# A decoder layer on one core: one opening stage in place of two, the first pair's norms and cross attention batch by batch, all steps laid anew

### Which function is being tuned?

```python
def attn(x):                                   # x: 16 x 256 x 128
    q, k, v = x @ Wq.T, x @ Wk.T * scale, x @ Wv.T
    p = softmax(where(causal, q_h @ k_h.T, -inf))      # 16 heads of 8
    return (layernorm(p @ v_h) * gamma + beta) @ Wo.T
def xattn(c, q):                               # c: 16 x 64 x 128
    p = softmax((q @ Wq.T + bq) @ (c @ Wk.T).T / sqrt(128))
    return (p @ (c @ Wv.T + bv)) @ Wo.T + bo
def ffn(x):
    g = entmax15(x @ Wr + br)                  # 8 gates, those under 1e-9 are 0
    y = relu(x @ W1[e] + b1[e]) @ W2[e] + b2[e]        # 128 -> 512 -> 128
    return sum_e g[:, e] * y[e]
x = x + attn(layernorm(x)); x = x + xattn(ctx, layernorm(x)); x = x + ffn(layernorm(x))
```

### What does the change do?

Five things change.

1. **One opening phase.** FIRST_Z and FIRST_A become one table FIRST, in which the Z part and whole A part of pair 0 and the Z part of pair 1 stand in one order; pair 1's steps have higher numbers (T1, Q, K, V 1, MAX 12 to 23, MT 2 and 3, SC 16 to 19). The operations on every tile are the same as before. Pair 1's transposed rows go to a tile of their own, `uT`.
2. **Batch by batch.** In that phase the steps SA, NA, TA, WO, T2, XS, PT, XO and T3 exist twice, each on two of the four tiles, as two chains with semaphores "a" and "b" (SA 0 to 2 and 3 to 5, TA 0 and 1, and so on). Every one of them has half the instructions or half the columns; POOL's four small operations per norm have the same number per half.
3. **keep_clock.** FILL is now keyed by step and number and sums to 105 matmuls, against 48.
4. **The tables of the other phases** (Z, A, X, G) have new numbers. All feed-forward chunks stand as they were, other steps move by up to some three slots, and K, GT, T2's neighbours and others change buffers. POOL's and SP's orders change in a few places: YM2 and YM3 go ahead of SA0 and SA1, and SC0's mask ahead of SA2.
5. In the opening w1r 0 to 3 stand together and early on ACT and POOL, and w2L stands on SP right behind MT1.

```diff
 Z_STEPS = [
-    Step("Q", 0, "t", pe=14.01, act=14.01, dve=13.03),
-    Step("K", 0, "m", pe=14.02, act=14.02, dve=13.04, sp=2.5),
+    Step("Q", 0, "t", pe=17.01, act=16.01, dve=17.01),
+    Step("K", 0, "s", pe=17.51, act=18.01, dve=18.01, sp=1.25),
...
-FILL = {("T1", 0): 4, "T1": 2, "TA": 2, "T2": 2, "T3": 2, "PT": 1, "XS": 1, "BT": 1, "MT": 1, "MAX": 1, "cT": 1}
+FILL = {("MAX", 0): 2, ("MAX", 1): 2, ("MAX", 2): 2, ("MAX", 5): 2, ("MAX", 6): 2, ("MAX", 9): 3, ("MAX", 13): 3, ("MAX", 14): 1, ("MAX", 16): 5, ("MAX", 19): 4, ("MAX", 22): 3, ("MAX", 23): 4, ("MT", 0): 1, ("MT", 1): 1, ("MT", 3): 4, ("PT", 1): 1, ("PV", 1): 1, ("PV", 3): 1, ("PV", 6): 2, ("PV", 7): 1, ("SC", 0): 1, ("SC", 2): 5, ("SC", 4): 3, ("SC", 5): 1, ("SC", 8): 1, ("SC", 11): 2, ("SC", 16): 2, ("SC", 17): 2, ("SC", 18): 2, ("SC", 19): 5, ("T1", 0): 2, ("T2", 0): 2, ("T2", 1): 2, ("T3", 0): 1, ("XO", 1): 1, ("bias", 0): 1, ("cT", 0): 5, ("gwo", 0): 5, ("kp", 0): 3, ("vp", 0): 2, ("w1", 0): 2, ("w1", 6): 2, ("w1", 7): 1, ("xwk", 0): 3, ("xwv", 0): 4}
+PER = {"T1": 1, "Q": 1, "K": 1, "V": 1, "MAX": 12, "MT": 2, "SC": 16}
...
-    KINDS = [("Z", "W"), ("A", "Z"), ("X", "A", "Z"), ("X", "A", "Z", "G"), ("X", "A", "G"), ("X", "G"), ("G",)]
-    LOOP, ROUNDS = 3, NP - 3
+    KINDS = [("W", "A", "Z"), ("X", "A", "Z"), ("X", "A", "Z", "G"), ("X", "A", "G"), ("X", "G"), ("G",)]
+    LOOP, ROUNDS = 2, NP - 3
...
+    def z_pair(self, name, n):
+
+        return n // PER[name] if self.first else self.z
+
+    def tiles(self, h):
+
+        return range(2 * h, 2 * h + 2) if self.first else range(NT)
+
+    def chain(self, h):
+
+        return "ab"[h]
...
-    body(Phase(0, z=0))
-    body(Phase(1, a=0, z=1))
-    body(Phase(2, f=0, a=1, z=2))
+    body(Phase(0, a=0, z=0))
+    body(Phase(1, f=0, a=1, z=2))
...
-            def normalise(k, at, out, src):
-
-                act.wait_ge(rstd_made[k], at + 1)
-                for n in range(NT):
+            def normalise(k, at, out, src, ks, on):
+
+                act.wait_ge(rstd_made[on], at + 1)
+                for n in ks:
                     ins = act.activation(out[:, n, :], src[:, n, :], ACT.Identity,
                                          bias=drop[k][:, n:n + 1], scale=rstd[k][:, n:n + 1])
-                ins.then_inc(normed[k], 1)
+                ins.then_inc(normed[on], 1)
```

More of the change, by code:

```diff
@@ new lines @@
+    Step("MAX", 6, "s", pe=3.75, dve=4.25),
+    Step("MAX", 7, "t", pe=4, dve=4.5),
+    Step("MAX", 8, "s", pe=4.25, dve=4.75),
+    Step("MT", 0, "m", pe=4.5, dve=5, sp=0.75),
+    Step("wo", 0, "t", pe=4.75, act=3.25),
+    Step("bias", 0, "y", pe=5, act=4.25),
+    Step("MAX", 9, "t", pe=5.25, dve=5.25),
+    Step("vp", 0, "u", pe=5.5, act=4, dve=6.75),
+    Step("cT", 1, "m", pe=5.75, act=4.5, dve=6.25),
+    Step("xwo", 0, "v", pe=6, act=3.75, dve=7),
+    Step("NZ", 1, "-", act=6.25),
+    Step("MAX", 10, "s", pe=6.25, dve=5.75),
@@ L325, in __init__ @@
         self.order = {b: [s[0:2] for s in self.in_order("pe") if s.buf == b] for b in BUFFERS}
-        self.table_order = [s[0:2] for s in self.earlier("act") + self.in_order("act") if s.name in BY_HI]
+        self.first = kind == 0
+        self.table_order = [s[0:2] for s in self.in_order("act") if s.name in BY_HI]
     @staticmethod
@@ L1045, in step @@
                 if name == "PT":
-                    drained(pe, ph, "XS")
-                    last = transposes(dst, cp)
+                    drained(pe, ph, "XS", n)
+                    last = transposes(dst, cp, ph.tiles(n))
                 if name == "XO":
-                    drained(pe, ph, "PT")
+                    drained(pe, ph, "PT", n)
                     if ph.f is None:
                         drained(pe, ph, "vo")
-                    for k in range(NT):
+                    for k in ph.tiles(n):
                         w = slice(k * P, (k + 1) * P)
@@ L1255, in step @@
                 if name == "XS":
-                    act.wait_ge(cmax_made, ph.a + 1)
-                    for k in range(NT):
+                    act.wait_ge(cmax_made[ph.chain(n)], ph.a + 1)
+                    for k in ph.tiles(n):
                         h0 = (k // 2) * C
```

576 lines of the change are left out of this document (297 added, 279 removed).

### Where does the old version spend its time?

The page is one execution under the profiler, slowest core; times in us unless marked ns, Lnnn a source line. Parts: engine busy times, 40 slices in busy tenths (PEclk is TensorE's granted clock), DMA queues, the critical chain, the costliest instruction groups (busy, mean ns, idle before and its releaser), DMA issues.

```text
span 713.0 us, 14734 instructions
## 1 busy us (share of the span) xinstructions
PE 675.7 (95%) x4779; PEld 490.8 (69%) x4801; DVE 461.6 (65%) x957; ACT 419.0 (59%) x807; POOL 361.9 (51%) x578
## 2 busy tenths in 40 slices
PE   5889888999999999999999999999999999999995
PEld 3455555777767876687667776787668776776774
DVE  3572686457954797469865795579746986455542
ACT  3248534765568456864576556854676556665552
POOL 6046043645285337735574528534763547455364
PEclk9779997999999999999999999999999999999998
DMA  3604300080005300250007100530026000600230
GB/s 121 208 5 121 106 3 17 7 221 1 3 18 130 111 3 18 60 179 0 18 0 183 56 2 17 118 121 2 17 46 193 0 4 1 152 1 1 53 81 15
DMA packets 35281, 43.00 MB, mean 60 GB/s; under 512 B 2722, under 2 KB 18734, under 8 KB 35246
## 3 DMA queue, kind: packets, MB, share of 16 engines
q1 hardware_dynamic: 35246, 42.55, 21.9%
HBM read 10.04 MB, written 2.10 MB: 17 GB/s over the span
## 4 chain that ended last, share of the span: by engine, by line
PE 47%; issue 29%; POOL 10%; DVE 6%; ACT 5%; SPq 2%; DMA 1%; POOLq 1%; ACTq 0%; DVEq 0%
PE h_ps L884 6%; PE y_ps L884 4%; PE h_ps L886 4%; PE h_ps L885 4%; PE y_ps L886 4%; PE y_ps L885 4%; PE sbuf_s L977 4%; PE sbuf_s L963 3%; POOL acc L836 3%; POOL rstd_a L765 3%; POOL y_sb L833 2%; ACT ln L1198 2%; DVE negmax L1432 2%; PE sbuf_s L940 2%; PE sbuf_m L977 2%
## 5 line engine op out<-in xcount | busy, mean ns | idle before, releaser
L1516 DVE SCALAR_TENSOR_TENSOR h_lo<-h_ps,h_hi 128x512 fp32r<-128x512 f32 x256 | 173.2, 683 | 129.0 <-ACT h_hi L1270 126.9
L1270 ACT ACTIVATE h_hi<-h_ps 128x512 fp32r<-128x512 f32 x256 | 152.6, 599 | 137.8 <-PE h_ps L886 137.6
L756 POOL TENSOR_SCALAR_AFFINE_SELECT prob<-prob 128x512 f32<-128x512 f32 x128 | 81.2, 643 | 78.9 <-ACT prob L1251 75.1
L1432 DVE TENSOR_REDUCE negmax<-sbuf_s 128x4 f32<-128x1024 f32 (+1 forms) x96 | 113.4, 1215 | 9.7 <-PE sbuf_s L945 8.6
L884 PE MATMUL y_ps<-h_lo,w_hi 128*128 128x512 f32 x256 | 109.2, 427 | 4.6 <-DVE h_lo L1516 2.4
L884 PE MATMUL h_ps<-fT_lo,w_hi 128*128 128x512 f32 x256 | 112.0, 437 | 1.3 <-DVE h_lo L1516 0.6
L1251 ACT ACTIVATE prob<-sbuf_s 128x768 f32<-128x768 f32 x128 | 98.4, 811 | 20.9 <-PE sbuf_s L963 20.3
L762 POOL TENSOR_TENSOR vareps_a<-mv_a,eps_t 128x4 f32<-128x4 f32 x24 | 4.8, 202 | 191.9 <-DVE mv_a L1378 191.9
L886 PE MATMUL h_ps<-fT_hi,w_hi 128*128 128x512 f32 x256 | 101.6, 397 | 0.0
L885 PE MATMUL h_ps<-fT_hi,w_lo 128*128 128x512 f32 x256 | 101.5, 396 | 0.0
L886 PE MATMUL y_ps<-h_hi,w_hi 128*128 128x512 f32 x256 | 101.3, 396 | 0.0
(11 more groups left out here) (371 smaller groups left out, 1133.9 us busy)
## 6 DMA issues: line engine op xcount, KB each, us to landing
gate_b<-gT SPq DMA_DIRECT2D x64, 256.0 KB, 4.9
stacks<-qk SPq DMA_DIRECT2D x48, 256.0 KB, 3.0
x_t<-in_x_dram SPq DMA_DIRECT2D x8, 256.0 KB, 2.7
gate_b<-in_L_ffn_W_dram SPq DMA_DIRECT2D x1, 2048.0 KB, 9.5
x_r<-in_x_dram SPq DMA_DIRECT2D x8, 256.0 KB, 4.0
...
```

The source lines that it names most:

```text
L756: pool.affine_select(out=v, in_=v, compare_op=ALU.is_ge, fill=0.0, base=0, pattern=[[0, 2], [0, 2], [1, P]], channel_multiplier=-1).then_i ...
L1270: act.activation(h_hi[:, c % HB, :], h_ps[:, c % 2, :], ACT.Relu).then_inc(hhi_made, 1)
L1432: dve.tensor_reduce(negmax[:, tile, :].rearrange("p (j g) -> p j g", g=NG)[:, j:j + 2, gs], halves[buf].rearrange("p j (g s) -> p j g s", ...
L1516: dve.scalar_tensor_tensor(out=h_lo[:, c % HB, :], in0=h_ps[:, c % 2, :], scalar=0.0, in1=h_hi[:, c % HB, :], op0=ALU.max, op1=ALU.subtrac ...
```

### How fast was the old version?

| | before |
|---|---|
| runs, us | 728.18, 727.39, 715.51 (median 727.39) |
| profiled execution | 714.71, of which the span is 713.0 |
| PE / DVE / ACT / POOL busy | 95 / 65 / 59 / 51 % of the span |
| mean granted PE clock | 0.973 |
| opening (start to the first chunk's first matmul, at 118.3) | 118.3 |
| five steady rounds | 77.6 to 77.9 each |

### What did the forecast say?

PE was taken to bound the rounds without holes, and its low clock to be most of what the opening could win. From 714.7 us, -0.5 - 4.5 - 1.0 - 1.3 + 0.9 = -6.4 gave 708, range 700 to 721.

### Did it help?

The changed kernel takes 705.7 us (median of four executions, 704.1 to 707.6) beside 721.5 of the kernel before in the same session. But the profile shows that two terms of the sum were far off, in opposite directions, so the forecast was right in part by luck. The profiled execution of the changed kernel took 706.0, its span 704.3, against 714.7 and 713.0 before: 8.7 us less.

What follows compares the result with a forecast made beforehand.

Steps and rivals of the forecast that it cites:

- A: Start to the first SC: -0.5 us, with Q and K ahead of most tables; ends -2 and +2.
- The rival named for the page: Opening: w1's quarters on POOL hold up DVE's bias operations by at most 2.4 us, 710.7 us in all; chance 0.1.
- B: First SC to last PV: -4.5 us; clock -6.9, moved work -2.3, keep_clock +3.7, waits +1.0; ends -8, 0.
- C: Last PV to first chunk: -1.0 us; moved work +2.3, keep_clock +4.6, clock -3.3, last chain -3.2, waits -1.4; ends -5, +4.
- Rival 1: Clock does not hold in the opening, and added keep_clock matmuls cost PE time: 718 us or so; chance 0.17.
- The last chain: End of the opening, XO's result to first chunk: halves make it about 7 us in place of 10.2, -3.2.
- D: First chunks, H0 to LG: full clock in place of half, -1.3 us; ends -1.5 and 0.
- E: The rounds: 10 more breaks (a chunk's product behind some other step) at 0.09 us, +0.9 us; ends -2 and +6.
- Rival 3: K's transfers hold up MAX0 in every round: 717 us, chance 0.08; 0.04 for more than 2% slower.
- Rival 4: No effect, since DVE's chain and not PE sets the opening: 713 to 716 us; chance 0.06.
- Rival 2: Clock was the whole of it: all 15 us of lost PE time come back, 700 us; chance 0.15.

Runs made afterwards that it cites:

- the run with wide products: Changed kernel with the opening's V1, vo1, WO0 and WO1 replaced by 512-column products of equal PE time, first results not the reference's: 699.8 us.

### Why was the prediction right, and where it was wrong?

**A** (-0.5 forecast, -1.1 measured) was near for the wrong reason. The rival named for the page did come true, and was given 0.1. Timeline of the changed kernel, DVE's bias operation and POOL's quarters of w1:

```profile
36.23 3.25 DVE L1436 SCALAR_TENSOR_TENSOR w_lo<-w_lo,odd,prob 128x1024 fp32r<-128x1024 f32 x1
...
29.07 9.32 POOL L899 TENSOR_TENSOR w_lo<-gate_b,w_hi 128x1024 fp32r<-128x1024 f32 x4 [10.40 <-ACT w_hi L1258]
...
40.93 0.39 PE L957 MATMUL sbuf_s<-causal,ident_bf 128*128 128x512 bf16 x1 [1.59 <-DVE negmax L1477]
```

and of the kernel without keep_clock matmuls, in which the bias operation comes after the quarters have ended:

```profile
39.03 1.28 DVE L1436 SCALAR_TENSOR_TENSOR w_lo<-w_lo,odd,prob 128x1024 fp32r<-128x1024 f32 x1
...
28.40 9.29 POOL L899 TENSOR_TENSOR w_lo<-gate_b,w_hi 128x1024 fp32r<-128x1024 f32 x4 [9.82 <-ACT w_hi L1258]
```

Alone the operation takes 1.28 us, beside a quarter 2.9 to 3.3 in every run where the two met, and it ends 1.1 us after POOL's last quarter does (39.48 and 38.39), nearly its own length. It made next to no progress while POOL went on unhindered (2.33 us a quarter in both). By the Trainium skill, SBUF — State Buffer, section Who interferes with whom, one of the two blocks wholly; the trace agrees, 3.25 against 1.28 us. Behind it stand MAX10's and MAX11's reductions, and PE waits 1.59 us for them. So A lost up to 2 us here, of the 2.4 that the rival allowed. The meeting wasn't taken out in a kernel of its own, so what it costs at the end isn't shown.

**B** (-4.5, -4.3) held in the main: the clock, which was 0.51 from 43 to 57 us, is 0.94 over the stretch. It still fell once, from 50.8 to 54.2 us, behind a 128-column step (vo0). That costs 3.4 x 0.5 = 1.7 us which the sum had at nothing, so its terms for waits and keep_clock matmuls together were too dear by about as much.

**C** (-1.0, +4.6) is a step that failed. As a sum its parts were sound: without the fall of the clock the stretch is 44.2 us. The sum assumed full clock there because the kernel before had it, and the ends of the range (+4) came from fillers and collisions, not from the clock. What I had not looked at is that the new order brings V1, vo1, WO1 and WO0 together. "Rival 1" (clock) was put only where the clock was low before. The last chain was sized about right: from the second half's XO result to the first chunk 109.86 to 117.54, 7.7 us for the 7 forecast, and the halves are worth 2.2 of the 3.2 us. That POOL's four operations keep their time on halves was near: three of them take 0.19 us where they took 0.20, the fourth 0.70 where it took 1.01.

**D** (-1.3, -1.2) held.

**E** (+0.9, -6.7) is the other step that failed: it counted the wrong thing. The earlier trace rows did show 0.09 us between a chunk that another chunk follows (0.70) and one that PV follows (0.79), and I gave that price to every gap. It is the way into a group of small matmuls; there is as much again on the way out, and a gap with whole-array steps has none where it stands. By gaps the change was 10 more, by groups 21 fewer. The Trainium skill, TensorEngine Tiling (Array Packing), section Key Properties, has a line that I passed over: changing the tiling mode drains the engine. The trace agrees, with about 0.1 us each way; the page gives no price. C came out 5.6 us above its term and E 7.6 us below: the two errors nearly cancel, and that is the luck in the forecast.

Rival 3 (K's transfers holding up MAX0) did not appear. Rival 4 (no effect, DVE's chain) did not either: B's gain is there. Rival 1 (the clock does not hold) came in part, in C and for 3.4 us in B, but not with its sum. Rival 2 (all is clock) is refuted in its size: even with the nearly full clock of the run with wide products the opening is 7.1 us shorter (118.33 to 111.27), not 14. The range of 700 to 721 held; "wrong if the rounds change by over 0.5 us each" was the test that the forecast failed, at 0.8. The first chunk (117.5) missed the forecast's 110 to 113.
